# Triangular inverse of the delta rule in a packed 32-column layout on 32x32 tiles of the array

**Profile.** How to read it: one execution, slowest core, us unless ns; L and a number is a source line. 1 busy time by engine, 2 the same in 40 slices (tenths; PEclk the granted TensorE clock), 3 DMA queues, 4 the chain that set the end, 5 groups by cost and what they waited for, 6 DMA issues and landing times. The chain is left out here.

```text
span 5155.9 us, 89848 instructions
## 1 busy us (share of the span) xinstructions
PE 4399.7 (85%) x32358; PEld 3685.4 (71%) x32358; DVE 3577.3 (69%) x6169; ACT 2432.1 (47%) x5117; POOL 1928.1 (37%) x2063
## 2 busy tenths in 40 slices
PE   4888888888888888888888888689999588699998
PEld 4777777777777777777777777578778344478777
DVE  3788888788788888788788788655555455355554
ACT  2556566565656556566566556422222133122222
POOL 1444444344344444444344444233332211133332
PEclk8899999999999999899999999889999699699999
DMA  1000000000000000000000000010000000000000
GB/s 38 3 9 7 4 9 7 4 9 7 4 9 7 4 9 2 10 9 1 10 9 1 8 3 1 7 39 26 26 14 1 17 1 1 28 17 27 25 14 17
DMA packets 20743, 57.92 MB, mean 11 GB/s; under 512 B 4176, under 2 KB 11088, under 8 KB 18128
## 3 DMA queue, kind: packets, MB, share of 16 engines
q1 hardware_dynamic: 20304, 52.25, 3.0%
HBM read 50.15 MB, written 2.10 MB: 10 GB/s over the span
## 5 line engine op out<-in xcount | busy, mean ns | idle before, releaser
L763 DVE SCALAR_TENSOR_TENSOR d_cv<-d_raw,d_tabk,d_cv 128x512 f32<-128x512 f32 x768 | 685.2, 892 | 82.2 <-ACT d_cv L672 64.2
L1460 POOL TENSOR_TENSOR f_eil<-f_ea,f_eih 128x512 fp32r<-128x512 f32 x256 | 329.7, 1290 | 702.4 <-ACT f_eih L1429 702.4
L937 POOL TENSOR_TENSOR d_bh<-d_gm,cf 128x512 f16<-128x512 f32 x128 | 194.5, 1520 | 1013.7 <-DVE d_gm L812 1013.7
L721 ACT ACTIVATE d_tt<-a_bank 128x512 f16<-128x512 f32 (+1 forms) x768 | 426.2, 563 | 259.4 <-PE a_bank L562 259.3
L1443 ACT ACTIVATE f_eth<-f_bank 128x512 f32<-128x512 f32 x256 | 153.0, 598 | 785.8 <-PE f_bank L220 785.8
L826 DVE TENSOR_TENSOR d_pm<-a_bank,ch 128x512 f16<-128x512 f32 x640 | 429.1, 685 | 107.5 <-PE a_bank L550 103.7
L1520 DVE SCALAR_TENSOR_TENSOR f_ea<-f_eth,f_bank 128x512 f32<-128x512 f32 x256 | 176.0, 688 | 460.5 <-ACT f_eth L1443 460.5
L220 PE MATMUL f_bank<-f_xh,f_guh 128*128 128x512 f32 x1024 | 414.6, 405 | 25.9 <-PEq L110 25.9
L220 PE MATMUL f_bank<-f_xl,f_guh 128*128 128x512 f32 x1024 | 406.5, 397 | 0.0
L220 PE MATMUL f_bank<-f_xh,f_gul 128*128 128x512 f32 x1024 | 404.0, 394 | 0.0
L725 ACT ACTIVATE d_ut<-a_bank 128x512 f16<-128x512 f32 x640 | 387.6, 606 | 0.0
(11 more groups left out here) (286 smaller groups left out, 13075.5 us busy)
## 6 DMA issues: line engine op xcount, KB each, us to landing
f_gur<-in_gu SPq DMA_DIRECT2D x16, 1024.0 KB, 4.7
a_wr<-in_w SPq DMA_DIRECT2D x16, 768.0 KB, 4.3
f_dpr<-in_dp SPq DMA_DIRECT2D x16, 512.0 KB, 5.5
a_wor<-in_wout SPq DMA_DIRECT2D x16, 256.0 KB, 4.2
x<-in_x SPq DMA_DIRECT2D x1, 2048.0 KB, 8.9
f_sel<-in_sel SPq DMA_DIRECT2D x16, 128.0 KB, 2.0
out_x<-x SPq DMA_DIRECT2D x1, 2048.0 KB, 7.5
b_wr<-in_wqk SPq DMA_DIRECT2D x1, 1024.0 KB, 4.8
```

What stands on the lines that cost most here:

```text
L721: nc.scalar.activation(tt[rows, hs(h), cols], b3(xbank[h])[rows, :, cols], ACT.Copy).then_inc(M["t_ready"].handle, 1)
L763: m = nc.vector.scalar_tensor_tensor(y, raw[:, blk, :, j:j + P], tap(s.par, blk, j), y, ALU.mult, ALU.add)
L937: nc.gpsimd.tensor_tensor(bh[:, hs(h), :], bn[:, hs(h), :], tile_of(core.ident, HU), ALU.add).then_inc(M["bh_ready"].handle, 1)
L1460: nc.gpsimd.tensor_tensor(il[:, g, :], a3[:, m % 2, :], ih[:, g, :].bitcast(F32), ALU.subtract).then_inc(M["il"].handle, 1)
```

**Timings so far.**

- time, median of 3 runs: 5163.2 us (5159.28 to 5165.85)
- the profiled execution: 5157.61 us, span 5155.9 us
- instructions: 89848, of them 32358 matmuls and as many weight loads
- busy over the span: PE 4399.7 (85%), PEld 3685.4 (71%), DVE 3577.3 (69%), ACT 2432.1 (47%), POOL 1928.1 (37%)
- busy in the stretch 1000 to 2000 us: PE 861.84, PEld 755.23, DVE 828.11, ACT 609.20, POOL 438.66; granted clock 0.94
- mean of one f16 matmul 128x128 of level products: 217 to 230 ns

**Computes.**

```
def step(state, inp):            # over 512 tokens, for 4 batches x 32 value heads
    qt, kt, vt, gt, bt = inp
    state = state * jnp.exp(gt)[..., None, None]
    pred = jnp.einsum('bhk,bhkv->bhv', kt, state)
    delta = (vt - pred) * bt[..., None]
    state = state + kt[..., None] * delta[..., None, :]
    out = jnp.einsum('bhk,bhkv->bhv', qt, state)
    return (state, out)
```

**Modification.** The levels up to blocks of 32 no longer work on full 128 x 128 matrices. Only the four diagonal blocks of 32 x 32 of a unit hold anything there, so they are kept packed as 32 columns on 128 partitions (`tp`, `up`, `pp`), and each block is multiplied by a matmul of its own on its diagonal 32 x 32 tile of the array (`leaf(b)`). All eight units of a level lie in one PSUM bank half (8 x 32 = 256 columns) and are evicted by one instruction instead of two of 512 columns. The merge to 64 (P4, T4) and to 128 (P5, T5) works in blocks; `tt` and `ut` are made zero once and then written only in their blocks. The seed mask U and the transposition TR0 ahead of the levels give way to E (32 matmuls that transpose the leaves, and 4 that copy them) and S (two masked evictions). The split of levels into halves of four units goes away, in ORDER too.

```diff
-        self.ch = sb("ch", [P, 9, P], F16)
+        self.ch = sb("ch", [P, 4, P], F16)
         self.ident_h = self.ch[:, 0, :]
         self.nident_h = self.ch[:, 1, :]
-        self.merge = [self.ch[:, 2 + m, :] for m in range(7)]
+        masks = self.ch[:, 2:4, :].rearrange("p a n -> p (a n)")
+        self.merge = [masks[:, LEAF * m:LEAF * (m + 1)] for m in range(5)]
...
+    tp = sb("tp", [P, UNITS, LEAF], F16)
+    up = sb("up", [P, UNITS, LEAF], F16)
+    pp = sb("pp", [P, UNITS, LEAF], F16)
...
+    LEAVES = P // LEAF
+    FULL = 4
+    leaf = lambda b: slice(LEAF * b, LEAF * (b + 1))
+    b32 = lambda b_: b_[:, 0:UNITS * LEAF].rearrange("p (u n) -> p u n", n=LEAF)
+    b64 = lambda b_: b_[:, :].rearrange("p (u n) -> p u n", n=H)
+    low, high = slice(0, H), slice(H, P)
+    F_AT, N_AT, U_FULL = 6, 4, 7
...
-        elif name == "TR0":
-            for h in halves:
-                M["u_ready"].wait(pe, s.k, h + 1)
-                M["et_ready"].wait(pe, s.k, h + 1)
-                for u in range(HU):
-                    m = nc.tensor.transpose(b16(xbank[h], HU)[:, u, :], ut[:, HU * h + u, :], core.ident_h)
-                m.then_inc(M["tr_mm"].handle, 1)
+        elif name == "E":
+            for h in range(HALVES):
+                M["bh_ready"].wait(pe, s.k, h + 1)
+            M["et_ready"].wait(pe, s.k, 1)
+            for u in range(UNITS):
+                for b in range(LEAVES):
+                    m = nc.tensor.matmul(b32(xbank[0])[leaf(b), u, :], bh[leaf(b), u, leaf(b)], core.ident_h[leaf(b), leaf(b)],
+                                         start=True, stop=True)
+            m.then_inc(M["tr_mm"].handle, 1)
+            M["kqm_ready"].wait(pe, s.k, 1)
+            for b in range(LEAVES):
+                m = nc.tensor.matmul(b32(ybank[0])[leaf(b), :, :], core.ident_h[leaf(b), leaf(b)], bh[leaf(b), :, leaf(b)],
+                                     start=True, stop=True)
+            m.then_inc(M["tr_mm"].handle, 1)
         elif digit(name, "P"):
             lv = int(name[1:])
-            for h in halves:
-                M["t_ready"].wait(pe, s.k, 2 * lv + h + 1)
-                M["bh_ready"].wait(pe, s.k, h + 1)
-
-                out, lo, hi = (b3(xbank[h]), slice(0, P), slice(0, P)) if lv < LEVELS else \
-                    (b3(xbank[h])[H:P, :, 0:H], slice(0, H), slice(H, P))
-                for u in range(HU):
-                    m = nc.tensor.matmul(out[:, u, :], bh[lo, HU * h + u, hi], tt[lo, HU * h + u, lo],
-                                         start=True, stop=True)
-                m.then_inc(M["p_mm"].handle, 1)
+            if lv == 0:
+                M["seed_ready"].wait(pe, s.k, 2)
+            else:
+                M["t_ready"].wait(pe, s.k, lv)
+                M["p_ready"].wait(pe, s.k, lv)
+            if lv < FULL:
+                for u in range(UNITS):
+                    for b in range(LEAVES):
+                        m = nc.tensor.matmul(b32(xbank[0])[leaf(b), u, :], bh[leaf(b), u, leaf(b)], tp[leaf(b), u, :],
+                                             start=True, stop=True)
+            elif lv == FULL:
+                for u in range(UNITS):
+                    for b in range(0, LEAVES, 2):
+                        m = nc.tensor.matmul(b32(xbank[0])[leaf(b + 1), u, :], bh[leaf(b), u, leaf(b + 1)], tp[leaf(b), u, :],
+                                             start=True, stop=True)
+            else:
+                for u in range(UNITS):
+                    m = nc.tensor.matmul(b64(xbank[0])[high, u, :], bh[low, u, high], tt[low, u, low], start=True, stop=True)
+            m.then_inc(M["p_mm"].handle, 1)
         elif digit(name, "T"):
             lv = int(name[1:])
-            for h in halves:
-                M["p_ready"].wait(pe, s.k, 2 * lv + h + 1)
-                if lv:
-                    M["u_next"].wait(pe, s.k, 2 * (lv - 1) + h + 1)
-                out, lo, hi = (b3(xbank[h]), slice(0, P), slice(0, P)) if lv < LEVELS else \
-                    (b3(xbank[h])[H:P, :, 0:H], slice(0, H), slice(H, P))
-                for u in range(HU):
-                    m = nc.tensor.matmul(out[:, u, :], ut[hi, HU * h + u, hi], pm[hi, HU * h + u, lo],
+            M["p_ready"].wait(pe, s.k, lv + 1)
+            if lv == 0:
+                M["et_ready"].wait(pe, s.k, 2)
+            else:
+                M["t_ready"].wait(pe, s.k, lv + (lv > FULL))
+                M["u_next"].wait(pe, s.k, lv)
+            if lv < FULL:
+                for u in range(UNITS):
+                    for b in range(LEAVES):
+                        m = nc.tensor.matmul(b32(xbank[1])[leaf(b), u, :], up[leaf(b), u, :], pp[leaf(b), u, :],
+                                             start=True, stop=True)
+                m.then_inc(M["t_mm"].handle, 1)
+                for u in range(UNITS):
+                    for b in range(LEAVES):
+                        m = nc.tensor.matmul(b32(ybank[0])[leaf(b), u, :], pp[leaf(b), u, :], up[leaf(b), u, :],
+                                             start=True, stop=True)
+                m.then_inc(M["u_mm"].handle, 1)
+            elif lv == FULL:
+                for b in range(0, LEAVES, 2):
+                    nc.tensor.matmul(b64(xbank[1])[leaf(b), :, 0:LEAF], core.ident_h[leaf(b), leaf(b)], tp[leaf(b), :, :],
+                                     start=True, stop=True)
+                    nc.tensor.matmul(b64(xbank[1])[leaf(b + 1), :, LEAF:H], core.ident_h[leaf(b + 1), leaf(b + 1)],
+                                     tp[leaf(b + 1), :, :], start=True, stop=True)
+                    nc.tensor.matmul(b64(xbank[1])[leaf(b), :, LEAF:H], core.ident_h[leaf(b), leaf(b + 1)],
+                                     tp[leaf(b), :, :], start=True, stop=True)
+                for u in range(UNITS):
+                    for b in range(1, LEAVES, 2):
+                        m = nc.tensor.matmul(b64(xbank[1])[leaf(b), u, 0:LEAF], up[leaf(b), u, :], pp[leaf(b), u, :],
+                                             start=True, stop=True)
+                m.then_inc(M["t_mm"].handle, 1)
+            else:
+                for u in range(UNITS):
+                    m = nc.tensor.matmul(b64(xbank[1])[high, u, :], ut[high, u, high], pm[high, u, low], start=True, stop=True)
+                m.then_inc(M["t_mm"].handle, 1)
+        elif name == "TR0":
+            M["t_ready"].wait(pe, s.k, FULL + 2)
+            M["u_next"].wait(pe, s.k, FULL)
+            for u in range(UNITS):
+                for rows in (low, high):
+                    m = nc.tensor.matmul(b64(ybank[0])[rows, u, :], tt[rows, u, rows], core.ident_h[rows, rows],
                                          start=True, stop=True)
-                m.then_inc(M["t_mm"].handle, 1)
-                if lv == LEVELS:
-                    continue
-                for u in range(HU):
-                    m = nc.tensor.matmul(b3(ybank[h])[:, u, :], pm[:, HU * h + u, :], ut[:, HU * h + u, :],
-                                         start=True, stop=True)
-                m.then_inc(M["u_mm"].handle, 1)
+            m.then_inc(M["tr_mm"].handle, 1)
         elif name == "TR1":
-            for h in halves:
-                M["t_ready"].wait(pe, s.k, 2 * (LEVELS + 1) + h + 1)
-                for u in range(HU):
-                    m = nc.tensor.transpose(b16(ybank[h], HU)[:, u, :], tt[:, HU * h + u, :], core.ident_h)
-                m.then_inc(M["tr_mm"].handle, 1)
+            M["t_ready"].wait(pe, s.k, FULL + 3)
+            M["kqm_ready"].wait(pe, s.k, 2)
+            for u in range(UNITS):
+                m = nc.tensor.matmul(b64(ybank[1])[low, u, :], tt[high, u, low], core.ident_h[high, high], start=True, stop=True)
+            m.then_inc(M["tr_mm"].handle, 1)
...
-        elif name == "TR0":
-            for h in halves:
-                M["tr_mm"].wait(act, s.k, h + 1)
-                M["p_mm"].wait(act, s.k - 1, 12 + h + 1)
-                nc.scalar.activation(tt[:, hs(h), :], b16(xbank[h], HU), ACT.Copy).then_inc(M["t_ready"].handle, 1)
         elif digit(name, "T"):
             lv = int(name[1:])
-            for h in halves:
-                M["t_mm"].wait(act, s.k, 2 * lv + h + 1)
-                rows, cols = (slice(0, P), slice(0, P)) if lv < LEVELS else (slice(H, P), slice(0, H))
-                nc.scalar.activation(tt[rows, hs(h), cols], b3(xbank[h])[rows, :, cols], ACT.Copy
-                                     ).then_inc(M["t_ready"].handle, 1)
-                if lv < LEVELS:
-                    M["u_mm"].wait(act, s.k, 2 * lv + h + 1)
-                    nc.scalar.activation(ut[:, hs(h), :], b3(ybank[h]), ACT.Copy).then_inc(M["u_next"].handle, 1)
+            M["t_mm"].wait(act, s.k, lv + 1)
+            if lv < FULL:
+                nc.scalar.activation(tp[:, :, :], b32(xbank[1]), ACT.Copy).then_inc(M["t_ready"].handle, 1)
+                M["u_mm"].wait(act, s.k, lv + 1)
```

(110 more changed lines are left out.)

**Outcome.** The kernel now needs 1.1% more time.

The changed kernel takes 5217.91 us, median (5212.65 to 5222.07), beside 5163.49 us for the kernel before: 1.0106 of its time, 95% interval 1.0088 to 1.0123. It is 54 us slower. The profiled execution has a span of 5216.1 us, 60 us over the one before (5155.9 us).

The account below looks back on a forecast made before the run. VectorE and TensorE were both near their limit in the delta rule, with TensorE deciding afterwards. TensorE's work 1 to 3 us shorter plus shorter waits gave 3.5 us a step over 64 steps, about 220 us less: 4,950 us, range 4,790 to 5,240.

Parts of the forecast that it names:

- VectorE falls from 41 to some 35 us a step: Delta rule, per chunk step: masked passes shrink from about 9.7 to 3.7 us, so VectorE stops being the limit.
- The small matmuls are cheap because different tiles run beside one another: Inversion on TensorE: about 490 small matmuls at 10 to 15 ns, 5 to 7 us a step, replace about 8 us.
- The feared way to the slower side: Small matmuls cost 25 to 30 ns whatever their tile, TensorE 5 to 7 us more a step, about 5,350 us; slower: 0.24.
- TensorE waits less, since the seed mask's wait goes: Delta rule: TensorE's 3.8 us a step of seed wait partly goes, with fewer hold-ups behind a full VectorE.
- The matmuls that the change does not touch keep their durations: TensorE's other matmuls in the delta rule: no effect on them was priced, so they add nothing to the step.
- the rival: Follow-ups' other explanation: levels for all eight units at once make TensorE wait, the clock only follows; no chance given.

**Why the prediction was wrong.**

The prediction was 4,950 us (4,790 to 5,240 us), with a chance of 0.72 for faster; the kernel takes 5,218 us against 5,163 before and is slower. The time lies within the range, on the wrong side of before. The prediction added up 3.5 us less a step: TensorE's own work 1 to 3 us shorter, the rest from shorter waits, and nothing for the matmuls that the change leaves alone.

- **VectorE falls from 41 to some 35 us a step: right.** It was busy 828 us of 1,000 at 49.6 us a step, 41.1 us; after, 701 us of 1,000 at 50.5 us a step, 35.4 us.
- **The small matmuls are cheap because different tiles run beside one another: right.** Most groups of 32 start 6.5 ns apart (one kind 9 ns), where 10 to 15 were assumed. The matmuls that replace the old levels were put at 5 to 7 us a step and take 6.5; those that they replace were put at about 8 and took 9.8. All f16 matmuls of the inversion, the correction step included, went from 12.0 to 8.7 us a step. The feared way to the slower side, 25 to 30 ns for each small matmul and 5,350 us, did not happen. The Trainium skill, in "TensorEngine Tiling (Array Packing)", section Instruction Overhead, gives about 60 cycles of overhead for each matmul; at 2.4 GHz that is 25 ns, an estimate. The trace agrees only for matmuls on the same tile, which here come every fourth, 4 x 6.5 = 26 ns apart; between different tiles it does not hold.
- **TensorE waits less, since the seed mask's wait goes: true, at the low edge.** The sum needed 0.5 to 2.5 us a step from this and got 0.6 (idle time 7.0 to 6.4 us a step). The wait for the seed mask was 152 us in 2,000 (3.8 us a step) and did vanish, but others took its place. The largest waits of TensorE after, 1000 to 3000 us (us in total, times, longest):

```profile
PE a_bank L222 <- issue: 77.0, 14, 9.7
PE a_bank L674 <- issue: 60.3, 28, 2.2
PE a_bank L699 <- DVE d_oo L952: 40.6, 36, 1.9
PE a_bank L674 <- DVE d_qs L921: 21.6, 10, 2.2
PE a_bank L569 <- DVE d_up L878: 20.5, 22, 0.9
PE a_bank L551 <- POOL d_bh L997: 10.4, 9, 1.5
```

  The last five come to 153 us. TensorE now waits at the second half of `dl` (L674), behind the leaf transposition, where it used to wait ahead of TR0, and `gt` (L699) waits for VectorE's gated output.
- **The matmuls that the change does not touch keep their durations: the step that failed.** The prediction priced only the matmuls that the change replaces and put the effect on all others at nothing, without a reason. They did not stay. TensorE ran at 1.2 GHz for 14.8 us a step instead of 6.2, and the f32 matmuls that the change does not touch took 35.4 us instead of 30.7. The terms that the prediction did have gave 3.3 + 0.6 = 3.9 us a step, close to its 3.5. The 4.8 us that it had not outweigh them, and 0.9 us more a step, 63 times, is 56 of the 60 us between the two profiled executions.

**The main cause** is that loss of clock, and the runs tie it to how little of the array the small tiles use. Twelve matmuls of constants a step, added beside the level groups, turned 5,218 us into 5,162 when they used the full array and into 5,453 when they used one 32x32 tile, at the same count, columns and places. Ten full-array matmuls in the stretch where TensorE idled ahead of and behind the leaf transposition gave 5,134 us; with both fills it is 5,109 us, 1.1% under the kernel before, and the untouched matmuls are back at 30.9 us a step. The same ten in the kernel before the change gave 5,178 us, no gain. So the rival, that the levels for all eight units at once and their waits make the kernel slow, is out as the main cause: work was added, no wait was taken out of the program, and the time fell by 109 us.

How it comes about can be read from what TensorE did right before its clock fell. In the 63 steps before the change it fell 86 times, each time behind idle time (2.7 to 4.0 us of the last 4 us), and stayed low for 393 / 86 = 4.6 us on average. After, it fell 142 times and stayed low for 932 / 142 = 6.6 us; 30 of these stretches lasted over 13 us, where none before lasted over 11. Both show in stretches of 4 us of one step each (the number behind the busy times and counts is the granted clock). Before:

```profile
1384.00:1388.00 4.00, 2.58 (x15) 2.42 (x16) 3.92 (x7) 2.57 (x5) 1.02 (x2) 0.68 0.00 0
1388.00:1392.00 4.00, 3.98 (x46) 3.74 (x45) 3.07 (x5) 3.06 (x7) 3.13 (x4) 0.90 0.01 4
1392.00:1396.00 4.00, 4.00 (x47) 3.91 (x47) 3.67 (x8) 3.50 (x13) 3.58 (x5) 1.00 0.00 0
1396.00:1400.00 4.00, 3.86 (x41) 3.37 (x40) 3.50 (x6) 3.87 (x15) 1.99 (x4) 1.00 0.01 2
```

After:

```profile
1402.00:1406.00 4.00, 0.98 (x39) 0.69 (x38) 3.91 (x4) 0.63 (x1) 2.45 (x2) 0.80 0.00 0
1406.00:1410.00 4.00, 4.00 (x49) 3.51 (x48) 3.28 (x7) 2.47 (x4) 3.24 (x3) 0.50 0.02 4
1410.00:1414.00 4.00, 4.00 (x121) 3.80 (x120) 2.56 (x5) 1.84 (x10) 3.10 (x6) 0.85 0.01 4
1414.00:1418.00 4.00, 4.00 (x105) 2.98 (x105) 2.11 (x5) 2.32 (x11) 0.89 (x2) 0.58 0.00 0
```

The old dip behind the idle stretch of a step is still there; the clock comes back later behind it, and it falls again (the last row) while TensorE is busy all the time. Of the 142 falls 22 are of that kind. The small tiles are not alone there: of the 4 us ahead of such a fall they take 0.8 us on average; 1.9 us go to the sixteen matmuls of `sum`, which have one column each, and 1.2 us to `o`. Both stood there before the change too, but with full-array level groups between them. The Trainium skill, in "TensorE: Matmul & The Clock Gate", section What's actually happening, says that the gate is set "based on how busy the PE has been recently". The kernel before agrees: all its 86 falls came behind idle time. The pair of level fills does not, if busy is read as the profile's busy time: with PE busy 888 us of 1,000 (full array) and 891 us (one tile) the clock was 0.90 and 0.82.

Not all of the 4.8 us is clock. The untouched matmuls spent 11.6 us a step at 1.2 GHz instead of 4.1, and at half speed that is (11.6 - 4.1) / 2 = 3.8 us. Most of the other 1 us arises where TensorE goes from a full-array group to small tiles: at the full clock the last `o` matmul ahead of a level group takes 205 ns until the next one starts, against 112 ns ahead of a full-array group before; the last of `s` 309 against 216, the last of `gt` 202 against 109, the last of `sum` 180 against 112. With some ten such places a step this is about 0.9 us, an estimate from these spacings.

What stays open: the new order, all eight units of a level at once, was not run with full-array matmuls, so its own small part is not separated. And the change without its clock loss was not run, since every fill costs time of its own. From the rows, a step of 50.5 - (35.4 - 30.9) = 46.0 us would make about 5,218 - 63 x 4.5 = 4,935 us; that is an estimate, and it holds only if no other wait takes the place of the time saved.

**What to carry to other kernels.**

Packing small products on tiles of the array makes them cheap in TensorE's own time (448 of them took 4.7 us a step here), but the rest of the engine's work may pay through the clock. When a change thins out TensorE's work (smaller tiles, fewer columns), price the untouched matmuls at the clock they will get, and look at the granted clock by stretch first when the result is off. A few full-array matmuls of constants in idle stretches are a quick test of it, and may be worth keeping: here they made the change pay (5,109 us against 5,163 before).

**What the runs showed that was not expected.**

- Matmuls of 32 rows, 32 weights columns and 32 columns that go round four different tiles start 6.5 to 9 ns apart, weight loads included.
- Clock and busy time come apart: TensorE was busy 888 and 891 us in 1,000 at a granted clock of 0.90 and 0.82, where only the part of the array that twelve added matmuls a step used was different.
- A one-tile matmul of 512 columns counts for something: ten of them in idle time a step cut the time at 1.2 GHz from 14.8 to 11.8 us (ten on the full array, to 8.7). Twelve of them among the other work raised it to 20.3 us.
- The first small-tile matmul behind a full-array group starts 0.07 to 0.09 us later than a full-array one would.
